# Attention and a routed FFN on one core: the order of two steps in an attention body

**Profiler page.** The page is one execution under the profiler, slowest core; times in us unless marked ns, Lnnn a source line. Parts: engine busy times, 40 slices in busy tenths (PEclk is TensorE's granted clock), DMA queues, the critical chain, the costliest instruction groups (busy, mean ns, idle before and its releaser), DMA issues. The chain is left out here.

```text
span 548.5 us, 12556 instructions
## 1 busy us (share of the span) xinstructions
PE 486.7 (89%) x2889; PEld 320.8 (58%) x2890; DVE 281.7 (51%) x933; ACT 301.0 (55%) x947; POOL 264.8 (48%) x276
## 2 busy tenths in 40 slices
PE   8998799999989998307999999999999999999981
PEld 4665587777777776203655556566565555655550
DVE  0481589989999998852333333333333333333330
ACT  3455899989989989202434444444444444444430
POOL 7000237888888888760243443434343434334342
PEclk9799999999999999857999999999999999999997
DMA  8910034354354452243889988879899887888872
GB/s 243 356 57 1 11 134 140 122 180 164 113 184 139 145 172 95 90 163 67 129 117 152 131 138 125 136 123 134 134 151 137 127 131 133 124 135 138 133 110 26
DMA packets 158909, 71.85 MB, mean 131 GB/s; under 512 B 127852, under 2 KB 152097, under 8 KB 158881
## 3 DMA queue, kind: packets, MB, share of 16 engines
q1 hardware_dynamic: 134785, 52.66, 42.7%
q0 software_dynamic: 13296, 18.23, 19.2%
q10 hardware_dynamic: 10800, 0.63, 1.6%
HBM read 18.93 MB, written 24.63 MB: 79 GB/s over the span
## 5 line engine op out<-in xcount | busy, mean ns | idle before, releaser
L932 PE MATMUL ps<-w_hi,a_hi 128*128 x568 | 185.9, 327 | 23.7 <-DMA a_hi<-expert_rows 18.4
L504 POOL DMA_INDIRECT out<-x,note x71 | 110.9, 1562 | 187.5 <-DMA out<-x,note 80.5
L933 PE MATMUL ps<-w_lo,a_hi 128*128 x568 | 185.8, 327 | 0.0
L934 PE MATMUL ps<-w_hi,a_hi 128*128 x568 | 185.7, 327 | 0.0
L851 DVE SCALAR_TENSOR_TENSOR stage<-ps,stage 128x512 f32<-128x512 f32 x71 | 49.1, 691 | 141.1 <-PE ps L934 133.0
L614 ACT ACTIVATE stage<-stage 128x512 f16<-128x512 f32 x71 | 44.7, 630 | 99.2 <-DVE stage L851 99.2
L932 PEld LDWEIGHTS ps<-w_hi,a_hi 128*128 128x128 f16 x568 | 55.7, 98 | 65.5 <-issue 30.6
L943 PE MATMUL ps<-b_all,pT 128*128 128x264 f32 (+1 forms) x320 | 79.0, 394 | 13.2 <-DVE logit L766 11.5
L565 ACT ACTIVATE prob<-ps,bias 128x77 f32<-128x77 f32 x256 | 79.6, 357 | 11.4 <-DVE bias L788 11.2
L611 ACT ACTIVATE stage<-ps 128x512 f32<-128x512 f32 x71 | 42.4, 597 | 76.8 <-PE ps L934 70.1
L934 PEld LDWEIGHTS ps<-w_hi,a_hi 128*128 128x128 f16 x568 | 55.7, 98 | 37.0 <-issue 0.8
(11 more groups left out here) (166 smaller groups left out, 577.1 us busy)
## 6 DMA issues: line engine op xcount, KB each, us to landing
stage<-in_L_ffn_w_kernel SPq DMA_DIRECT2D x16, 512.0 KB, 3.8
x<-in_x SPq DMA_DIRECT2D x4, 1024.0 KB, 9.9
stage<-in_L_ffn_wo_kernel SPq DMA_DIRECT2D x8, 512.0 KB, 3.3
out<-x SPq DMA_DIRECT2D x32, 128.0 KB
expert_rows<-pad SPq DMA_DIRECT2D x11, 136.0 KB, 6.7
a_hi<-expert_rows SPq DMA_TRANSPOSE x71, 3.8
note<-expert_rows ACTq DMA_DIRECT2D x71, 1.0 KB, 2.8
a_hi<-stage SPq DMA_TRANSPOSE x71
```

What stands on the lines that cost most here:

```text
L504: nc.gpsimd.indirect_dma_start(out[:, :], bass.IndirectOffsetOnAxis(ap=note_u[:, sl, 1:2], axis=0), yo[:, sl, :], None, compute_op=ALU.add ...
L932: mm(dst, hi, w_hi_, start=first, stop=False)
L933: mm(dst, hi, w_lo_, start=False, stop=False)
L934: return mm(dst, lo, w_hi_, start=False, stop=final)
```

**Starting point.**

| | before |
|---|---|
| runs, us | 551.36, 551.62, 558.05 (median 551.62) |
| profiled execution, us | 550.26 |
| its span, us | 548.5 |
| PE, DVE, ACT, POOL busy over the span, us | 486.7, 281.7, 301.0, 264.8 |
| PE, DVE, ACT, POOL busy in 138 to 160 us (22 us) | 20.49, 20.20, 20.29, 19.04 |
| granted clock in 138 to 160 us | 1.00 |
| reciprocals (L759) of the attention stage | 32, first at 59.1 us, last at 218.0 us |

**Task.**

```python
x = x + xattn(layernorm(x), ctx)     # x (4, 1024, 256), ctx (4, 77, 192), 8 heads of 64
x = x + ffn(layernorm(x))            # 8 experts, top 2, hidden 512
# xattn: softmax((xn Wq)(ctx Wk)^T / 8) (ctx Wv) Wo + bo
# ffn:   sum over the two chosen experts of share * (silu(xn w0) * (xn w1)) wo
```

**Patch.** On VectorE the residual sum (L764) and the logits (L766) of tile i-2 now stand ahead of the reciprocal of tile i (L759). On ScalarE the copy of the transposed tile to its float16 high half (L557) moves from the start of body i+1 to body i, behind the normalization of tile i+4 and ahead of the copy of the weights (L582). The order on TensorE, GpSimd and the DMA queues stays.

```diff
@@ act body @@
             def body(i, q, live, pair, part):
-                if live(2):
-                    t, sl = i + 2, q % 2
-                    act.wait_ge(s["xT_ready"], t + 1)
-                    need(act, s["scores_ready"], t - 1)
-                    nc.scalar.activation(xT_hi[:, sl, :], ps[:, BX, 0:D], ACT.Copy).then_inc(s["xhi_ready"], 1)
                 if live(0):
                     t, sl = i, q % 2
                     act.wait_ge(s["bias_ready"], t + 1)
...
                     nc.scalar.activation(xn[:, sl, :], one(x, t), ACT.Identity, bias=nmr1[:, bass.ds(t, 1)],
                                          scale=rstd1[:, bass.ds(t, 1)]).then_inc(s["xn_ready"], 1)
+                if live(3):
+                    t, sl = i + 3, (q + 1) % 2
+                    act.wait_ge(s["xT_ready"], t + 1)
+                    need(act, s["scores_ready"], t - 1)
+                    nc.scalar.activation(xT_hi[:, sl, :], ps[:, BX, 0:D], ACT.Copy).then_inc(s["xhi_ready"], 1)
                 if part(0):
@@ dve body @@
-                if live(0):
-                    t, sl = i, q % 2
-                    dve.wait_ge(s["e_ready"], t + 1)
-                    need(dve, s["pr_ready"], t - 1)
-                    v.reciprocal(rtot[:, sl, :], tot[:, sl, :]).then_inc(s["rtot_ready"], 1)
-
                 if live(-2):
                     t, n, wp = i - 2, q % 2, (q - 2) // 2 % 2
                     dve.wait_ge(s["y_ready"], t + 1)
                     v.tensor_tensor(one(x, t), ps[:, BY, 0:D], one(x, t), ALU.add).then_inc(s["x1_ready"], 1)
                     dve.wait_ge(s["gx_ready"], t + 1)
                     v.tensor_tensor(logit[:, wp, n, :], ps[:, BY, D:DX], gx[:, (q + 2) % 4, :], ALU.add).then_inc(s["logit_ready"], 1)
+                if live(0):
+                    t, sl = i, q % 2
+                    dve.wait_ge(s["e_ready"], t + 1)
+                    need(dve, s["pr_ready"], t - 1)
+                    v.reciprocal(rtot[:, sl, :], tot[:, sl, :]).then_inc(s["rtot_ready"], 1)
+
                 if pair(5):
```

**Outcome.** The kernel now needs 1.7% more time.

| | before | after |
|---|---|---|
| median, us | 551.49 (548.96 to 558.05, 4 runs) | 558.91 (557.01 to 564.14, 4 runs) |
| ratio to before, 95% interval | 1 | 1.0166 [1.0103, 1.0229] |
| profiled execution and its span, us | 550.26, 548.5 | 558.96, 557.2 |
| VectorE busy over the span, us | 281.7 | 294.2 |
| first matmul of the expert stage, us from the start | 250.13 | 259.01 |

The kernel is slower. The expert stage begins 8.9 us later and the span is 8.7 us longer, so all of the loss lies ahead of that stage. It is a longer loop: in the stretch of the table four bodies take 1.46 us more. VectorE executes the same instructions, yet it is busy 12.5 us longer.

A forecast was written before the change was run, and what follows sets the result against it. Four coupled engines, none far from full, set the attention stage's time, with nearly full GpSimd capping the gain at 5.9 us. 16 pairs at 0.1 to 0.3 us give 2 to 5 us; 3 off 551.6 makes 548.6 us, range 544 to 555.

The forecast's parts named there:

- The slip takes about half of that: Attention loop, GpSimd: its product's slip in even bodies uses about half of the 5.9 us of variance waits capping the gain.
- The gain: Attention loop: VectorE sheds some 0.9 us of waits per pair (10.7 us), exponentials start earlier; ScalarE gains at most 11 us.
- The late reciprocal: Even bodies, VectorE: the reciprocal comes about 0.55 us later, and GpSimd's product, which begins directly on it, slips as far.
- The other side: Rival: even bodies' late reciprocal passes in full through GpSimd's chain, 15 times 0.5 us, 559 us; no separate chance given.
- ScalarE meeting TensorE sooner: Attention loop, ScalarE: it meets TensorE's transposes sooner after the odd body's normalization, an estimated wait of 0.2 us per pair.

**Why the prediction was wrong.**

The forecast was 548.6 us (544 to 555), a gain of 3 us. It came out at 558.91 us against 551.49, slower by 1.7%. That is outside the range, though the interval of the ratio, 1.0103 to 1.0229, lies mostly in the class that was given 91%, within 2%; slower by over 2% had 4%.

**The main cause.** In even bodies the exponentials are done long before VectorE reaches the reciprocal, so putting residual sum and logits ahead of it only delays it by some 0.5 us. GpSimd, nearly full, takes the delay on, and its later instructions fall on VectorE operations with which they can't overlap: the second scatter of a pair takes 1.55 us instead of 1.08, and the bias of odd bodies 1.15 us instead of 0.16. With the reciprocal ahead of the two again in even bodies only, the kernel takes 549.41 us (ratio 1.0010 [0.9975, 1.0045]); with it ahead again in odd bodies only, it still takes 558.75 us. That the delay of even bodies causes the loss is shown. How the loss divides between delay, scatter and bias is less sure.

**"The slip takes about half of that" (the step that failed).** GpSimd's waits for the variance, 5.9 us, were taken as the cap of the gain, the slip of its product as using up about half of them, and every duration stayed as it was. The slack did give way by half, from 5.9 to 3.0 us in the stage and by 0.20 us in the pair read. But the second scatter added 0.47 us in a pair, and the bias, 0.99 us longer, made VectorE late with everything behind it, the variance and the next reciprocal among it. With residual sum and logits of odd bodies put ahead of the weights' low half, so that this half starts behind the start of the scatter, the kernel takes 552.12 us and four bodies 21.59 us instead of 22.75; the kernel before takes 21.29. So 1.16 of the 1.46 us in four bodies went with that edit, and 0.30 us stayed, with GpSimd still waiting 0.47 or 0.55 us for the even reciprocal. Most of the loss therefore seems to be the collision and not the delay itself. This is not shown in full, as the same edit brings the logits of odd bodies forward.

**The gain (failed too).** VectorE's waits before the reciprocal and for the transposed high half were expected to shrink, and did, from 13.4 to 6.0 us and from 5.8 to 2.6 us. ScalarE's exponentials were to start earlier by it. Nothing of that shortened the loop: with the late reciprocal of even bodies taken back and all else changed, four bodies take 21.22 us against 21.29 before. There VectorE saves 6.5 us of waits before the reciprocal, and 3.0 us come back as waits for TensorE's scores. With ScalarE's part alone the kernel takes 549.07 us, ratio 0.9993 [0.9954, 1.0032].

**The late reciprocal (right in kind and size).** It was expected 0.55 us later in even bodies, with GpSimd's product slipping as far. GpSimd's new wait is 0.47 or 0.55 us, in alternate pairs.

**The other side was named but thought unlikely.** It was priced at 15 times 0.5 us, 559 us, close to what came, but in part by luck. Its mechanism, the delay passing in full through GpSimd's chain, was half of the story: the chain's own slack did absorb some, and the stretched scatter made up for it. Two things in the trace before should have raised its chance. The bias of the odd body began at 157.21 us, just as GpSimd's product ended at 157.25, so any delay of that product against VectorE had to bring the two together. And one second scatter was already a long one, begun behind the start of the low half:

```profile
216.16 0.95 DVE L734 SCALAR_TENSOR_TENSOR w_lo<-stage,w_hi 128x768 f16<-128x768 f32 x1
216.40 1.55 POOL L436 DMA_INDIRECT expert_rows<-rows,row_at  x1 [0.30 <-issue]
```

**ScalarE meeting TensorE sooner (right, and harmless).** An estimated 0.2 us in a pair was set down for it. In the changed kernel the high half waits for TensorE's transposes 4.8 us in 12 cases, 0.20 and 0.16 us in two of them. With ScalarE's part alone it waits 5.7 us in 15 cases, before 3.2 us in 2, largely out of time in which ScalarE otherwise waited for the bias (11.2 us before, 4.5 us there).

**Why the two engines collide.** For the bias the trace shows a full block, not a slowdown: in the odd bodies of the changed kernel it starts between 0.01 us ahead of GpSimd's product and 0.27 us behind its start, takes 1.27 to 1.00 us and ends 0.03 to 0.05 us behind it. With its input moved to PSUM it takes 0.16 us under the same product. The Trainium skill, page "SBUF — State Buffer", section "Who interferes with whom", states that VectorE and GpSimd share a pair of SBUF ports as an exclusive lock, which `tensor_scalar` can claim when its operands meet the conditions of a two-port mode. The rows agree: 1.15 us with input and output in SBUF, 0.16 us from PSUM. The same section says that a VectorE operation with two inputs in SBUF contends with a GpSimd instruction that reads SBUF. The rows agree in two cases: with the bias reading PSUM, the next such operation (`row_ch`) took 0.95 us instead of 0.15 under the product, and the scatter ended 0.84 us after the low half ended. They don't agree where the scatter starts first: 0.22 us ahead of the low half, it took 1.08 us, and the low half, which runs beside it, its usual 0.95 us.

**What to carry to other kernels.**

Before delaying an instruction that feeds another engine, list which operations of the two engines run beside each other now and after the shift, for VectorE and GpSimd above all: a duration read in a trace holds only while the same operations run beside it. A step moved up to fill a wait belongs only in the bodies that have the wait; here the odd ones had it and the even ones paid. Even there it need not pay: the time that VectorE saved in odd bodies shortened nothing that could be measured. And where an operation of 0.16 us starts just as the other engine's ends, that is an edge to keep away from, not slack.

**What the runs showed of the hardware.**

- A `tensor_scalar` of 8 elements per partition out of SBUF took 1.15 us beside GpSimd's product of 1.22 us and ended 0.04 us after it; from PSUM it took 0.16 us. The wait then fell on the next VectorE operation with two inputs in SBUF, 0.95 us instead of 0.15.
- An indirect scatter of GpSimd that began 0.23 us behind a VectorE operation with two inputs in SBUF took 1.55 us and ended 0.84 us after that operation's end. One that began 0.22 us ahead of the operation took 1.08 us, one that began 0.41 us ahead 0.97 us, and the VectorE operation took its usual 0.95 us both times. In these rows the scatter is held up by an operation that already runs, and neither holds up the other when the scatter is first.
- The profile counts such a wait as busy time of the engine that waits: VectorE's busy time grew by 12.5 us with the same instructions, and no row of waits names it.
